# Layer 0's feed-forward in pieces of 512 columns, with a one-matmul spread of the global maxima

### Which function is being tuned?

```python
def act_qdq(x):
    qmax = 2.0 ** (ACT_BITS - 1) - 1.0
    scale = jnp.maximum(jnp.max(jnp.abs(x)) / qmax, 1e-12)
    return jnp.clip(jnp.round(x / scale), -qmax - 1.0, qmax) * scale
...
x = act_qdq(x)
up = act_qdq(x @ lpbq_dequant(w_up).T)
gate = act_qdq(x @ lpbq_dequant(w_gate).T)
sig = fixed_qdq_u16(jax.nn.sigmoid(gate))
gate = act_qdq(gate * sig)
o = act_qdq(gate * up)
return o @ lpbq_dequant(w_down).T
```

### What does the change do?

VectorE and ScalarE treat gate, sigmoid and up in three pieces of 512 columns and hand them to each other. `pe_scales` is now one matmul for each scale: its weights are the column of maxima repeated 128 times, its data the identity matrix, so that each partition receives all 128 maxima, and VectorE takes the maximum of them on every partition. The `gu` copy is gone. The last scale of up and of gate times sigmoid is no longer multiplied in piece by piece but goes into one factor, which the residual applies. Each of the four parts of the absorbed products has a PSUM bank of its own at a place of its own in TensorE's queue, the fillers are fewer, and the down matmuls go chunk by chunk.

```diff
--- before.py
+++ after.py
@@ -885,26 +887,25 @@
             eng.dma_start(Wo, wo.rearrange("(g p) n -> p g n", p=P)).then_inc(sem(tag + "_wvo"), 16)
 
 
-        def dve_scales(dve, tag, n, count):
-
-            dve.wait_ge(sem("gT"), count)
-            nc.vector.tensor_reduce(gr[0:n, 0:1], bank(7)[0:n, 0:P], X, ALU.max).then_inc(sem("g_step"), 1)
+        def dve_scales(dve, n, count, col, least=1e-12):
+
+            dve.wait_ge(sem("gB"), count)
+            nc.vector.tensor_reduce(gmx[:, 6:6 + n], bank(7)[:, 0:n * P].rearrange("p (s k) -> p s k", s=n), X, ALU.max)\
+                .then_inc(sem("g_step"), 1)
             dve.wait_ge(sem("g_step"), 3 * count - 2)
-            nc.vector.tensor_scalar(gr[0:n, 1:1 + n], ident[0:n, 0:n], gr[0:n, 0:1], None, ALU.mult)\
-                .then_inc(sem("g2"), 1)
-            dve.wait_ge(sem("gB"), count)
-            nc.vector.tensor_scalar(gq[:, 2:2 + n], bank(7)[:, 256:256 + n], 1.0 / 32767.0, 1e-12,
-                                    ALU.mult, ALU.max).then_inc(sem("g_step"), 1)
+            nc.vector.tensor_scalar(gsc[:, col:col + n], gmx[:, 6:6 + n], 1.0 / 32767.0, least, ALU.mult, ALU.max)\
+                .then_inc(sem("g_step"), 1)
             dve.wait_ge(sem("g_step"), 3 * count - 1)
-            nc.vector.reciprocal(gq[:, 4:4 + n], gq[:, 2:2 + n]).then_inc(sem("g_step"), 1)
+            nc.vector.reciprocal(gsc[:, col + n:col + 2 * n], gsc[:, col:col + n]).then_inc(sem("g_step"), 1)
             dve.wait_ge(sem("g_step"), 3 * count)
 
         def pe_scales(pe, n, count):
+
             pe.wait_ge(sem("g0"), count)
-            nc.tensor.transpose(bank(7)[0:n, 0:P], gq[:, 0:n], ident).then_inc(sem("gT"), 1)
-            pe.wait_ge(sem("g2"), count)
-            nc.tensor.matmul(bank(7)[:, 256:256 + n], cf[0:n, C_ONE:C_ONE + P], gr[0:n, 1:1 + n],
-                             start=True, stop=True).then_inc(sem("gB"), 1)
+            for s in range(n):
+                ins = nc.tensor.matmul(bank(7)[:, s * P:(s + 1) * P], gsc[:, s:s + 1].to_broadcast([P, P]), ident,
+                                       start=True, stop=True)
+            ins.then_inc(sem("gB"), 1)
 
 
         @block.sync
@@ -973,6 +974,7 @@
             nc.gpsimd.memset(mhalf[:, :], -0.5).then_inc(sem("fills"), 1)
             nc.gpsimd.memset(magic[:, 0:1], MAGIC)
             nc.gpsimd.memset(magic[:, 1:2], -MAGIC)
+            nc.gpsimd.memset(magic[:, 2:3], MAGIC + 32768.0)
             pool.wait_ge(sem("fills"), 1)
             pool_ln(pool, "l0a")
             pool_ln(pool, "l0b")
@@ -1055,19 +1057,35 @@
                                      bank(FB[k])[:, 0:3 * P].rearrange("p (g n) -> p g n", g=3), ACT.Copy)\
                     .then_inc(sem("fwTs"), 1)
             act_products(act, "w1", range(4), (bank(0), bank(1)))
-            act_products(act, "w1", range(4, 5), MISC)
-
-            act.wait_ge(sem("gate"), 2)
-            nc.scalar.activation(tl[:, 1536:3072], tl[:, 0:1536], ACT.Tanh, scale=0.5).then_inc(sem("up"), 1)
-            act_products(act, "w1", range(5, 8), MISC)
-
-            up = tq[:, 0:1536]
-            nc.scalar.activation(up, PS[:, 1536:3072], ACT.Identity, bias=magic[:, 0:1], scale=gu[:, 3:4])\
-                .then_inc(sem("up"), 1)
-            act.wait_ge(sem("up"), 2)
-            nc.scalar.activation(up, up, ACT.Identity, bias=magic[:, 1:2]).then_inc(sem("up"), 1)
-            act.wait_ge(sem("up"), 3)
-            nc.scalar.activation(up, up, ACT.Copy, scale=gu[:, 1:2]).then_inc(sem("up"), 1)
+            act_products(act, "w1", [4], [bank(3)])
+
+            gate, up = tl[:, 0:1536], tq[:, 0:1536]
+            sg, gs = tq[:, 1536:3072], tl[:, 1536:3072]
+            act.wait_ge(sem("g_step"), 6)
+            nc.scalar.activation(ffn(gate, 2), bank(2), ACT.Identity, bias=magic[:, 0:1], scale=gsc[:, 6:7])\
+                .then_inc(sem("f_act"), 1)
+            for c in range(FC):
+                act.wait_ge(sem("f_dve"), 3 + c)
+                nc.scalar.activation(ffn(gs, c), ffn(gate, c), ACT.Tanh, scale=0.5).then_inc(sem("f_act"), 1)
+                act.wait_ge(sem("f_act"), 2 + 2 * c)
+                nc.scalar.activation(ffn(sg, c), ffn(gs, c), ACT.Identity, bias=magic[:, 2:3], scale=32768.0)\
+                    .then_inc(sem("f_act"), 1)
+            for c in range(FC):
+                nc.scalar.activation(ffn(up, c), bank(3 + c), ACT.Identity, bias=magic[:, 0:1], scale=gsc[:, 7:8])\
+                    .then_inc(sem("f_act"), 1)
+                act.wait_ge(sem("f_act"), 8 + 2 * c)
+                nc.scalar.activation(ffn(up, c), ffn(up, c), ACT.Identity, bias=magic[:, 1:2])\
+                    .then_inc(sem("f_act"), 1)
+            act.wait_ge(sem("g_step"), 9)
+            for c in range(1, FC):
+                nc.scalar.activation(ffn(gs, c), ffn(gs, c), ACT.Identity, bias=magic[:, 0:1], scale=gsc[:, 9:10])\
+                    .then_inc(sem("f_act"), 1)
+            act_products(act, "w1", [5], [bank(6)])
+            act_products(act, "w1", [6], [bank(0)])
+            act_products(act, "w1", [7], [bank(1)])
+            act.wait_ge(sem("g_step"), 12)
+            nc.scalar.activation(ffn(gs, 2), ffn(gs, 2), ACT.Identity, bias=magic[:, 0:1], scale=gsc[:, 11:12])\
+                .then_inc(sem("f_act"), 1)
 
             act.wait_ge(sem("ln_T"), nth("l3") - 1)
             nc.scalar.activation(yT[:, :], bank(6), ACT.Copy).then_inc(sem("yT3"), 1)
@@ -1185,49 +1203,73 @@
             dve_ln(dve, "l2", xs, (sem("x_sum"), 2))
             dve.wait_ge(sem("ln_rows"), nth("l2"))
             y512 = yn[:, :, :].rearrange("p t n -> p (t n)")
-            nc.vector.tensor_reduce(gq[:, 0:1], y512, X, ALU.max, apply_absolute_value=True).then_inc(sem("g0"), 1)
-            dve_scales(dve, "x", 1, 1)
+            nc.vector.tensor_reduce(gsc[:, 0:1], y512, X, ALU.max, apply_absolute_value=True).then_inc(sem("g0"), 1)
+            dve_scales(dve, 1, 1, 2)
             dve.wait_ge(sem("ln_T"), nth("l2") - 1)
 
-            nc.vector.tensor_scalar(yT[:, :], bank(6), gq[:, 4:5], MAGIC, ALU.mult, ALU.add).then_inc(sem("fy"), 1)
+            nc.vector.tensor_scalar(yT[:, :], bank(6), gsc[:, 3:4], MAGIC, ALU.mult, ALU.add).then_inc(sem("fy"), 1)
             dve.wait_ge(sem("fy"), 1)
-            nc.vector.tensor_scalar(yT[:, :], yT[:, :], -MAGIC, gq[:, 2:3], ALU.add, ALU.mult).then_inc(sem("fy"), 1)
+            nc.vector.tensor_scalar(yT[:, :], yT[:, :], -MAGIC, gsc[:, 2:3], ALU.add, ALU.mult).then_inc(sem("fy"), 1)
             gate, up = tl[:, 0:1536], tq[:, 0:1536]
             sg, gs = tq[:, 1536:3072], tl[:, 1536:3072]
-            dve.wait_ge(sem("fg"), 3)
-            nc.vector.tensor_reduce(gq[:, 0:1], PS[:, 0:1536], X, ALU.max, apply_absolute_value=True)
-            dve.wait_ge(sem("fu"), 3)
-            nc.vector.tensor_reduce(gq[:, 1:2], PS[:, 1536:3072], X, ALU.max, apply_absolute_value=True)\
+            for c in range(2 * FC):
+                dve.wait_ge(sem("fg" if c < FC else "fu"), c % FC + 1)
+                ins = nc.vector.tensor_reduce(gmx[:, c:c + 1], bank(c), X, ALU.max, apply_absolute_value=True)
+            ins.then_inc(sem("g_max"), 1)
+            dve.wait_ge(sem("g_max"), 1)
+            nc.vector.tensor_reduce(gsc[:, 0:2], gmx[:, 0:6].rearrange("p (s c) -> p s c", s=2), X, ALU.max)\
                 .then_inc(sem("g0"), 1)
-            dve_scales(dve, "gu", 2, 2)
-            nc.vector.tensor_copy(gu[:, :], gq[:, 2:6])
-            nc.vector.tensor_scalar(gate, PS[:, 0:1536], gq[:, 4:5], MAGIC, ALU.mult, ALU.add).then_inc(sem("gate"), 1)
-            dve.wait_ge(sem("gate"), 1)
-            nc.vector.tensor_scalar(gate, gate, -MAGIC, gq[:, 2:3], ALU.add, ALU.mult).then_inc(sem("gate"), 1)
-            dve.wait_ge(sem("up"), 1)
-
-            nc.vector.tensor_scalar(sg, tl[:, 1536:3072], 32768.0, MAGIC + 32768.0, ALU.mult, ALU.add)\
-                .then_inc(sem("sg"), 3)
-            dve.wait_ge(sem("sg"), 3)
-            nc.vector.tensor_scalar(sg, sg, -MAGIC, 65535.0, ALU.add, ALU.min).then_inc(sem("sg"), 1)
-            dve.wait_ge(sem("sg"), 4)
-            nc.vector.scalar_tensor_tensor(gs, sg, 2.0 ** -16, gate, ALU.mult, ALU.mult).then_inc(sem("sg"), 1)
-            dve.wait_ge(sem("sg"), 5)
-            nc.vector.tensor_reduce(gq[:, 0:1], gs, X, ALU.max, apply_absolute_value=True).then_inc(sem("g0"), 1)
-            dve_scales(dve, "gs", 1, 3)
-            nc.vector.tensor_scalar(gs, gs, gq[:, 4:5], MAGIC, ALU.mult, ALU.add).then_inc(sem("sg"), 1)
-            dve.wait_ge(sem("sg"), 6)
-            nc.vector.tensor_scalar(gs, gs, -MAGIC, gq[:, 2:3], ALU.add, ALU.mult).then_inc(sem("sg"), 1)
-            dve.wait_ge(sem("sg"), 7)
-            dve.wait_ge(sem("up"), 4)
-            nc.vector.tensor_tensor(gs, gs, up, ALU.mult).then_inc(sem("sg"), 1)
-            dve.wait_ge(sem("sg"), 8)
-            nc.vector.tensor_reduce(gq[:, 0:1], gs, X, ALU.max, apply_absolute_value=True).then_inc(sem("g0"), 1)
```

(92 more changed lines are left out.)

### What did one profiled run look like?

One profiled execution on the slowest core, in us unless ns is written; L12 is line 12 of the kernel. 1 busy time (PEld: TensorE's weight loads), 2 busy tenths in 40 slices (PEclk: granted clock), 3 DMA queues, 4 the chain that ended last, 5 costly groups with the idle time before them and its releaser, 6 DMA issues.

```text
span 707.1 us, 13755 instructions
## 1 busy us (share of the span) xinstructions
PE 637.2 (90%) x5715; PEld 397.1 (56%) x5715; DVE 528.6 (75%) x817; ACT 406.9 (58%) x503; POOL 80.6 (11%) x86
## 2 busy tenths in 40 slices
PE   3687989999989889999999999999999999888997
PEld 3543555666657534355666666666666666544332
DVE  4556788886455665979889898989898955167997
ACT  1332777789313123466776777777777788512553
POOL 2702830000010000000000000000000000730121
PEclk9998899999999879999999999999999999999999
DMA  9303400000130000000000000000000000800000
GB/s 227 63 1 75 111 17 2 1 2 1 49 105 1 1 0 1 0 2 1 2 1 2 1 2 1 2 1 2 2 1 2 2 2 3 267 0 1 2 0 16
DMA packets 25687, 17.22 MB, mean 24 GB/s; under 512 B 14084, under 2 KB 23556, under 8 KB 25604
## 3 DMA queue, kind: packets, MB, share of 16 engines
q1 hardware_dynamic: 25621, 16.30, 8.8%
HBM read 16.02 MB, written 0.26 MB: 23 GB/s over the span
## 4 chain that ended last, share of the span: by engine, by line
PE 54%; DVE 22%; issue 4%; ACT 4%; POOL 2%; DMA 1%; SPq 0%; DVEq 0%; ACTq 0%; POOLq 0%
PE PS L349 6%; PE PS L350 6%; PE PS L351 6%; DVE Pl L526 6%; PE PS L324 6%; PE PS L364 5%; PE PS L368 5%; PE PS L366 4%; DVE mx L534 3%; PE PS L836 2%; POOL ctxNl L754 2%; DVE Ql L1329 2%; DVE pool L570 2%; PE PS L404 2%; PE PS L762 1%
## 5 line engine op out<-in xcount | busy, mean ns | idle before, releaser
L526 DVE TENSOR_TENSOR Pl<-pool,Ph 128x1024 f16<-128x1024 f32 (+1 forms) x136 | 169.6, 1247 | 31.7 <-ACT Ph L481 31.0
L534 DVE TENSOR_REDUCE mx<-PS 128x1 f32<-128x401 f32 (+1 forms) x272 | 152.1, 579 | 34.7 <-PE PS L324 33.2
L472 ACT ACTIVATE pool<-PS 128x1024 f32<-128x1024 f32 (+1 forms) x136 | 139.0, 1022 | 60.2 <-PE PS L351 55.9
L481 ACT ACTIVATE Ph<-pool 128x1024 f16<-128x1024 f32 (+1 forms) x136 | 143.7, 1056 | 46.2 <-PE PS L368 44.5
L364 PE MATMUL PS<-ctxNh,Ph 128*128 128x97 f16 (+1 forms) x1088 | 158.1, 206 | 12.5 <-DVE pool L570 8.8
L368 PE MATMUL PS<-ctxNh,Pl 128*128 128x97 f16 (+1 forms) x1088 | 157.7, 207 | 0.0
L366 PE MATMUL PS<-ctxNl,Ph 128*128 128x96 f16 (+1 forms) x1088 | 157.3, 205 | 0.0
L364 PEld LDWEIGHTS PS<-ctxNh,Ph 128*128 128x128 f16 (+1 forms) x1088 | 105.8, 97 | 35.1 <-issue 14.5
L366 PEld LDWEIGHTS PS<-ctxNl,Ph 128*128 128x128 f16 (+1 forms) x1088 | 105.6, 97 | 13.2
L349 PE MATMUL PS<-Qh,ctxTh 104*128 104x512 f16 (+3 forms) x272 | 104.8, 385 | 1.5 <-DVE Qh L539 1.3
L368 PEld LDWEIGHTS PS<-ctxNh,Pl 128*128 128x128 f16 (+1 forms) x1088 | 105.5, 97 | 0.0
(11 more groups left out here) (251 smaller groups left out, 819.7 us busy)
## 6 DMA issues: line engine op xcount, KB each, us to landing
pool<-in_ctx_dram SPq DMA_DIRECT2D x8, 432.0 KB, 3.7
ctxTh<-in_L_ffn_w_dram SPq DMA_DIRECT2D x12, 256.0 KB, 5.5
pool<-in_ctx_dram SPq DMA_DIRECT2D x8, 144.0 KB
pool<-in_L_xattn_Wq_dram SPq DMA_DIRECT2D x2, 512.0 KB, 4.6
pool<-in_L_xattn_Wo_dram SPq DMA_DIRECT2D x2, 512.0 KB, 8.6
ctxTl<-in_L_ffn_w_dram SPq DMA_DIRECT2D x4, 256.0 KB, 6.0
pool<-in_L_xattn_Wkv_dram SPq DMA_DIRECT2D x2, 384.0 KB, 8.8
ch<-in_ch_dram SPq DMA_DIRECT2D x1, 552.0 KB, 8.1
```

The source lines that it names most:

```text
L472: nc.scalar.activation(P32[0:n, at], PS[0:n, at], ACT.Exp).then_inc(t.sem("exp"), 1)
L481: nc.scalar.activation(Ph[0:n, at], P32[0:n, at], ACT.Copy).then_inc(t.sem("p_high"), 1)
L526: nc.vector.tensor_tensor(Pl[0:n, at], P32[0:n, at], Ph[0:n, at], ALU.subtract).then_inc(t.sem("p_low"), 1)
L534: nc.vector.tensor_reduce(mx[:, b % 2, k:k + 1], o[:, 0:t.slices[k % t.ns][1]], X, ALU.max)\
```

### What were the times without the change?

| What | Value |
|---|---|
| Median of 3 runs | 705.07 us (703.87 to 709.19) |
| Profiled execution, time | 708.92 us |
| Profiled execution, span | 707.1 us |
| TensorE, VectorE, ScalarE busy over the span | 90%, 75%, 58% |
| Largest magnitude of the LayerNorm's output: start | 227.63 us |
| Scales ready (reciprocal's start): input; gate and up | 229.95; 240.25 us |
| Scales ready: gate times sigmoid; product with up | 254.74; 262.13 us |
| Third spread's first matmul: start | 253.25 us |
| Residual's start, behind the down matmuls | 268.33 us |
| Granted clock 234 to 240 us; 240 to 250 us | 1.00; 0.61 |
| Granted clock 250 to 256 us; 262 to 268 us | 0.79; 0.72 |

### Did it help?

The edit saved 0.84% of the run time.

| | Before | After |
|---|---|---|
| Median of 20 executions | 707.38 us (703.09 to 712.53) | 701.2 us (697.06 to 706.85) |
| Profiled execution: span | 707.1 us | 696.4 us |
| TensorE, VectorE, ScalarE busy over the span | 90%, 75%, 58% | 90%, 75%, 59% |

The ratio is 0.9916, 95% interval 0.9897 to 0.9935. On 707.38 us that is 5.9 us less (4.6 to 7.3).

A forecast was written before the change was run, and what follows sets the result against it. One chain was taken to pace layer 0's feed-forward, with TensorE's own queue of products and fillers on it. Savings of 3.6, 0.9, 1.6, 0.2, 0.4 and 1.1 sum to 7.8 us, giving 697.3 us, range 694.0 to 701.0.

The forecast's parts named there:

- The step from the second scales to this spread: Layer 0 feed-forward: third maximum ready 9.3 us after the second scales, where its spread started after 12.9: 3.6 us saved.
- A ScalarE pass over one: Sizing of the pieced feed-forward: ScalarE takes 0.5 to 0.6 us for each pass over a piece of 512 columns.
- The maxima of gate and up: Gate and up matmuls: taking their maxima piece by piece behind the matmuls saves 0.9 us.
- The spreads and the dropped copy: Four spreads of maxima, each 0.4 us net shorter, together 1.6, plus 0.2 for a dropped copy.
- The copy: Dropping one copy in the feed-forward saves 0.2 us.
- The product with up: Multiplication with up: its rescaling steps overlap on two engines, saving 0.4 us.
- The term of the stage that was mis-sized: End of the feed-forward: down matmuls of 3.33 us start after the first piece rather than the third, saving 1.1 us.
- the attention moves up whole: Attention behind the feed-forward: it should start earlier by the full saving.
- the stage sum: All savings predicted for layer 0's feed-forward added together: 7.8 us.
- The rival: TensorE at half clock through the feed-forward delays third and fourth spread by about 2 us each: 705.5 us, no gain.
- the sum is all on the path: Whole kernel: all 7.8 us saved in the feed-forward shorten the kernel's time.
- A gain of over 1%: Whole kernel: faster by over 1% was given a chance of 0.58.

### Where the prediction held and where it failed

The main cause of the gain is that the spread of the third maximum, that of gate times sigmoid, no longer waits in TensorE's queue. The step from the second scales to this spread took 12.72 us before and 8.94 after, 3.8 of the 7.4 us that the stage lost, and 2.65 of these are the wait. Before, 48 products (7.81 us) and 12 fillers (4.57 us) stood in TensorE's queue ahead of the small matmul that spreads the maximum, and the maximum was ready 2.7 us before it. It was the fillers that held it: taking out those 12 alone, with the products left in place, shortened this step of the kernel before by 2.55 us, and the spread then started 0.15 us behind its maximum. The forecast had 3.6 us for the step. The Trainium skill says in "TensorE: Matmul & The Clock Gate", "Step-by-step: what each phase is for", that matmuls stay in program order and only weight loads are pulled ahead; the traces agree, as a ready spread sat 2.7 us behind fillers that nobody reads. The other 1.13 us of the step come with the pieces of 512 columns. A ScalarE pass over one was sized at 0.5 to 0.6 us, and took 0.61 to 0.81; as VectorE paces all but the first piece, that cost the step little.

The maxima of gate and up, taken piece by piece behind the matmuls, were to save 0.9 us and saved 0.88. The spreads and the dropped copy were to save 1.8; they saved 1.47, and where two maxima are spread at once only 0.16 with the copy: four passes take 0.71 us and VectorE's reduction over 256 columns 0.42. The copy, forecast at 0.2, is worth 0.07 of that: with the one-matmul spread and the copy this place took 1.69 us, with the spread alone 1.62. With the one-matmul spread added to the old layout without the 12 fillers, the four places took 1.28 us less than in the kernel before. The product with up was to save 0.4 and saved 0.82.

The term of the stage that was mis-sized is the last one, down matmuls of 3.33 us that start after the first piece, worth 1.1 us; it was worth 0.46 in the first trace of either kernel. They started early, but TensorE had worked only 2.02 us of the 6 before them and was granted 0.62 of its clock, so that they took 4.33 us. The forecast took their duration from a trace in which the clock was 0.72, and did not ask what clock they would get in the new layout. It is not a fixed loss: in a second trace of the same kernel, and in the one with 24 more ScalarE instructions, they took 2.92 us at full clock, and the attention behind took 1.7 us more instead. So the claim that the attention moves up whole held in some traces and not in others. With 26 fillers ahead of the fourth spread instead of 14 both the down matmuls and the attention had the full clock, but the fourth spread started 1.68 us late and the stage was 37.47 us, no shorter. What sends the low clock to the one place or the other is not shown.

All in all the stage sum was 7.8 us in the forecast and 7.41 in those two traces, 7.2 with the attention on the mean of four traces with the new layout. That the sum is this close is in part luck, as 0.64 us too much in the last term and 0.33 in the spreads stand against 0.42 too little in the product and 0.18 in the third spread's step. The rival, that TensorE stays at half clock and delays the spreads until nothing is gained, came in for single steps only: 26 fillers delayed the fourth spread by 1.68 us, the 14 of the change by nothing (0.05 us).

The step that failed outside the stage is that the sum is all on the path: 0.6 to 1.0 us of it were lost again behind the last instruction. The new layout has more VectorE instructions, and this moves one 8 KB fetch of them into the writing of the output, whose landing went from 2.3 to between 2.9 and 3.3 us. With 24 idle memsets at VectorE's start the fetch came 14.2 us before the output's last packet ended, and the output landed after 2.3 us again; with 24 copies at ScalarE's start it landed after 3.0. The Trainium skill says in "Runtime: NRT & Kernel Launch", "Instruction fetch mechanics", that each sequencer fetches its next block by a DMA queue of its own while it executes the current one; the traces agree that fetches run beside the work, but show those of VectorE and of ScalarE in one queue (counted with those ahead of the span, either padding made its 26 packets of 8 KB 27), and show what such a fetch costs when it meets a transfer that somebody waits for.

7.2 less 0.8 is 6.4 us, in line with the 5.9 (4.6 to 7.3) measured. Six more executions of the same kernel beside 29 of the kernel before gave less, 4.1 us (2.5 to 5.7); why is open. In that comparison the kernel with the old pieces, without the 12 fillers and with the one-matmul spread, was as fast as the whole change (703.00 and 703.06 us). So the executions show the gain of the fillers and the spreads together, and that the pieces add to it is shown by the traces alone.

The time itself, 697.3 us with a range from 694.0 to 701.0, was missed at 701.2 us. Of the 3.9 us between, 2.3 are the starting point: the median before was 705.07 us in three executions and 707.38 in twenty, and the forecast took the sum off the former. The other 1.6 are the smaller gain, 6.2 us between the two medians where 7.8 were forecast: 0.6 in stage and attention, about 0.8 at the end, and 0.2 that the scatter does not let one place. A gain of over 1% was called likelier than not; it was 0.84% (0.65 to 1.03).

### What carries over to other kernels?

Fillers that keep TensorE busy stand in the same in-order queue as the small matmuls that the path waits for: count them at half clock, and check that the last one ends before the wait that follows it. Where pieces overlap, a stage gains what its waits allow. But the low stretch of the clock, worth some 1.5 us here, falls into one stage in one trace and into the next stage in another, so compare a stage together with the one behind it, and its length rather than the span. Start a forecast from as many executions as will judge it: three were 2.3 us off. After a change of the instruction count look also at the end of the kernel: the landing of the output may have moved.

### What did the runs show of the hardware that was not expected?

The same 24 down matmuls took 2.92 us at a granted clock of 1.00 and 4.33 us at 0.62. Six fillers of 512 columns took 1.47 us, or 2.74 us at a granted clock of 0.50.

The output of 256 KB is written by 512-byte packets of some 28 ns; one 8 KB packet of VectorE's instructions among them took 311 to 696 ns, and the landing of the whole came 0.6 to 1.0 us later.

ScalarE's passes over 512 columns with a bias or scale column take 0.72 to 0.81 us, not a third of the 1.63 us for 1536 columns. "ScalarE: Activation LUTs" of the Trainium skill, "What ACT_TABLE_LOAD costs", has about 280 ns + 0.833 ns a column for a bias column and 93 ns more for a second one; at 512 columns that is 0.71 and 0.80 us by estimate, and the traces show 0.72 (bias only) and 0.76 to 0.81 (bias and scale).
